# Transposes of the identity into a free PSUM bank at eight places in a decoder block

### What does this kernel compute?

```python
def _L0_attn_ref(x, wq, wk, wv, wo, q_scale, k_scale):
    q, k, v = (einsum('bse,ehd->bshd', x, w) for w in (wq, wk, wv))
    attn = softmax(einsum('bqhd,bkhd->bhqk', rms_norm(q, q_scale), rms_norm(k, k_scale)))
    return einsum('bqhd,hde->bqe', einsum('bhqk,bkhd->bqhd', attn, v), wo)
...
x = x + _L0_attn_ref(_layernorm(x), ...)                   # 16 heads of 128
x = x + _L0_xattn_ref(_layernorm(x), ctx_2048, ...)        # retention, 4 heads, then a gate
x = x + _L0_ffn_ref(_layernorm(x), ...)                    # 16 experts, top 4, and a shared one
```

### What does the change do?

A helper issues a number of 128x128 transposes of the identity into a PSUM bank that nothing reads until it is written again. It is called at eight places: twice in the last attention round (20 each; the first call waits until the last values have left the bank), after the first two flips of attention (28) and after its second projection (24), at the start of the retention block (36) and after its normed rows are flipped (16), after the first two gates of mix (44), and ahead of the first expert step (46). Nothing else differs.

```diff
+def keep_busy(nc, bank, ident, count):
+    for _ in range(count):
+        nc.tensor.transpose(bank[:, 0:P], ident[:, :], ident[:, :])
...
                     turn(i, k, 0)
+                if not more:
+                    pe.wait_ge(v_ready, 2 * i + 2)
+                    keep_busy(nc, bank[0], ident, 20)
                 flip_probs(i, 0)
...
                 if more:
                     project(j, 5, new)
+                else:
+                    keep_busy(nc, bank[0], ident, 20)
                 weigh(i, 3)
...
                 first_flip(0)
                 first_flip(1)
+                keep_busy(nc, bank[3], ident, 28)
                 pe.wait_ge(first_lo, 2)
...
                         first_flip(3)
+                    if n == 1:
+                        keep_busy(nc, bank[3], ident, 24)
                 pe.wait_ge(first_lo, 4)
...
                 def first():
+                    keep_busy(nc, bank[7], ident, 36)
                     keys(0, 0)
                     keys(0, 1)
                     ln_flips()
+                    keep_busy(nc, bank[7], ident, 16)
                     keys(0, 2)
...
                 gate(0, 1)
+                keep_busy(nc, out_bank[0], ident, 44)
                 flip(0, 0)
...
+            keep_busy(nc, down_bank[0], ident, 46)
             runs(pe, step, lambda n: n == RANK_STEP)
```

### What did one profiled run look like?

How to read it: one execution, slowest core, us unless ns; L and a number is a source line. 1 busy time by engine, 2 the same in 40 slices (tenths; PEclk the granted TensorE clock), 3 DMA queues, 4 the chain that set the end, 5 groups by cost and what they waited for, 6 DMA issues and landing times. The chain is left out here.

```text
span 2303.4 us, 38297 instructions
## 1 busy us (share of the span) xinstructions
PE 2174.9 (94%) x13202; PEld 1917.7 (83%) x13202; DVE 1385.9 (60%) x2533; ACT 991.9 (43%) x2080; POOL 487.3 (21%) x474
## 2 busy tenths in 40 slices
PE   5999999999999999998687979999999999999998
PEld 4888888887888887887476759999999999999997
DVE  5666665556655566666366745425666666666466
ACT  3444444445444454444362221214666566665111
POOL 1222232223222222232123400740000000000451
PEclk9999999999999999999798989999999999999999
DMA  5233232222322121111433442755888888888675
GB/s 223 98 108 100 95 108 73 73 73 74 110 73 73 58 69 55 64 46 54 126 117 111 155 151 92 288 209 162 292 275 267 283 274 276 271 280 272 222 242 197
DMA packets 194883, 356.43 MB, mean 155 GB/s; under 512 B 9857, under 2 KB 128769, under 8 KB 184961
## 3 DMA queue, kind: packets, MB, share of 16 engines
q1 hardware_dynamic: 184576, 322.01, 43.0%
q0 software_dynamic: 10240, 33.56, 4.2%
HBM read 255.92 MB, written 91.23 MB: 151 GB/s over the span
## 5 line engine op out<-in xcount | busy, mean ns | idle before, releaser
L80 PE MATMUL attn_bank<-weights_w,weights_xt 128*128 128x512 f32 x768 | 310.1, 404 | 14.3 <-DVE attn_qk L675 5.0
L81 PE MATMUL attn_bank<-weights_w,weights_xt 128*128 128x512 f32 x768 | 303.8, 396 | 0.0
L82 PE MATMUL attn_bank<-weights_w,weights_xt 128*128 128x512 f32 x768 | 303.1, 395 | 0.0
L903 POOL TENSOR_TENSOR attn_rms<-attn_sums,all_neg_half 128x4 f32<-128x4 f32 x128 | 135.8, 1061 | 746.7 <-DVE attn_sums L671 746.7
L561 ACT ACTIVATE attn_probs<-attn_bank,attn_neg_max 128x256 f32<-128x256 f32 x256 | 119.3, 471 | 300.4 <-DVE attn_neg_max L694 300.4
L80 PE MATMUL moe_gate<-moe_hT,moe_g_w 128*128 (+1 forms) x736 | 208.6, 283 | 8.2 <-DMA moe_hT<-xt_scratch 8.2
L80 PE MATMUL moe_up<-moe_hT,moe_u_w 128*128 (+1 forms) x736 | 210.1, 286 | 0.7 <-DVE moe_u_w L2384 0.7
L2191 POOL DMA_INDIRECT all_rows<-slot_out,moe_slot x64 | 68.1, 1064 | 668.2 <-DMA slot_out<-moe_y 611.0
L82 PE MATMUL moe_gate<-moe_hT,moe_g_w 128*128 (+1 forms) x736 | 208.6, 283 | 0.0
L81 PE MATMUL moe_gate<-moe_hT,moe_g_w 128*128 (+1 forms) x736 | 208.5, 283 | 0.0
L82 PE MATMUL moe_up<-moe_hT,moe_u_w 128*128 (+1 forms) x736 | 207.6, 282 | 0.0
(11 more groups left out here) (329 smaller groups left out, 5704.8 us busy)
## 6 DMA issues: line engine op xcount, KB each, us to landing
moe_d_raw<-in_w_down SPq DMA_DIRECT2D x48, 768.0 KB, 5.8
moe_g_raw<-in_w_gate SPq DMA_DIRECT2D x48, 704.0 KB, 5.8
moe_u_raw<-in_w_up SPq DMA_DIRECT2D x48, 704.0 KB, 5.6
moe_hT<-xt_scratch SPq DMA_DIRECT2D x32, 1024.0 KB, 5.9
weights_xt<-xt_scratch SPq DMA_DIRECT2D x31, 1024.0 KB, 6.4
slot_rows<-attn_zeros SPq DMA_DIRECT2D x24, 1024.0 KB, 8.6
moe_x_rows<-slot_rows SPq DMA_DIRECT2D x32, 512.0 KB, 5.8
slot_out<-moe_y SPq DMA_DIRECT2D x32, 512.0 KB, 6.5
```

The lines of the kernel that those rows point to most:

```text
L80: nc.tensor.matmul(out, a_hi, b_lo, start=start, stop=False)
L81: nc.tensor.matmul(out, a_lo, b_hi, start=False, stop=False)
L82: return nc.tensor.matmul(out, a_hi, b_hi, start=False, stop=stop)
L903: nc.gpsimd.tensor_tensor(rms[:, n, :], sums[:, n, :], neg_half[:, 0:HG], ALU.pow).then_inc(rms_ready, 1)
```

### How long did it take before?

| | us |
|---|---|
| time, median of 3 runs | 2306.51 (2306.25 to 2306.58) |
| the profiled execution's own time | 2305.17 |
| its span in the profile | 2303.4 |
| TensorE matmuls busy | 2174.9 (94%) |
| TensorE weight loads busy | 1917.7 (83%) |
| VectorE busy | 1385.9 (60%) |
| ScalarE busy | 991.9 (43%) |
| GpSimd busy | 487.3 (21%) |
| mean granted TensorE clock | 0.982 of full speed |

### Faster or slower?

New time over old: 0.9972, so close to no change.

| | us |
|---|---|
| kernel before, median of 11 runs beside the change | 2304.17 (2297.33 to 2307.93) |
| kernel after, median of 11 runs | 2298.62 (2291.56 to 2304.45) |
| ratio | 0.9972, 95% interval 0.9959 to 0.9985 |
| profiled execution after, its span | 2299.31, 2297.5 |

The change makes the kernel faster by 0.28%, which is 6.5 us of 2304 (2304.17 x 0.0028); the medians lie 5.6 us apart. Single executions of one kernel lie up to 13 us apart, so a place worth 2 us can't be read from a few times; the stages of the profiles tell more.

The account below looks back on a forecast made before the run. TensorE was taken to set the end almost everywhere, with half-speed restarts after eight waits. Gains at those places summed to 10.5 us, cut by about a third to about 7.5: 2299 us, range 2294 to 2303.5.

Parts of the forecast that it names:

- The mechanism: At eight TensorE waits, unread transposes keep the clock from restarting at half speed and add nothing to the path.
- one slow restart: After a TensorE wait, twelve projection matmuls take 4.9 us against about 2.9: about 2.0 us, mostly on the path.
- The filling behind the second projection: 24 transposes, 3.2 us in a wait of 3.99; the third projection was to gain 2.0 us.
- the round: Last attention round, fillings of 20 transposes, 2.7 us in a wait of 3.53: together 2.5 us gained.
- The 28 ahead of the first projection: Filling before the first projections, to gain 2.0 us there.
- Retention's two: Fillings at the start of retention; its first keys were to gain 1.5 us.
- The 46 ahead of the experts: Experts' start: 46 transposes, 6.2 us in a wait of 8.2, to gain 1.5 us.
- A third: Taken off 10.5 us, for freed time meeting VectorE or a DMA and the clock falling after early-ending fillings: about 7.5.
- the 44 transposes: First gates of mix: at 0.13 us each 5.9 us in a wait of 6.97, to gain 1.0 us.
- The fear that the fillings begin at half speed and outlast their waits: 28, 36 and 46 transposes outlast waits by 3 us more than the clock returns: 2309.5 us; slower by over 0.2%: 0.03.

### Why was the prediction right in its sum and wrong in its places?

The forecast was 2299 us and faster; measured were 2298.62 us, and 6.5 us of gain by the ratio against 7.5 forecast. The mechanism was right. That the sum came out so near is partly luck: the places that were priced too high and those that were priced too low offset each other.

- Main cause, as forecast: the transposes keep TensorE at the full clock through a wait, so that the product behind it doesn't restart at half speed. With one transpose at each of the eight places the kernel took 0.9998 of the time before (0.9988 to 1.0009) and the third projection 5.29 us; with the 24 in place it took 2.85 to 2.87, and the whole change 0.9972. The mean granted clock went from 0.982 to 0.990, and behind the second projection from 0.50 to 1.00. The Trainium skill says in "TensorE: Matmul & The Clock Gate" (What's actually happening): "the default state is throttled, and activity releases the throttle". These traces agree: matmuls of 0.63 us behind an empty wait, 0.39 behind a filled one.
- The step that failed: one slow restart was priced at 2.0 us, and most of it was held to lie on the path wherever it occurs. The size was about right, 2.3 us at both places where it was measured; what failed is that it lies on the path wherever it occurs. It does at two places. The filling behind the second projection (priced 2.0) saved 2.3 us there, of which 1.4 were left at the fifth projection, since that waits for VectorE; the second filling of the last attention round saved 2.3 on its output product (the round was priced 2.5). With these two fillings alone the kernel took 0.9982 of the time before (0.9969 to 0.9995), which is 4.2 us.
- Five places brought nothing that can be measured: with their fillings alone the kernel took 0.9997 (0.9988 to 1.0006), 0.7 us, although its granted clock rose as much as with the other three alone (0.985 in both, 0.981 before). Half speed that is taken off where TensorE waits next brings no time that shows. The 28 ahead of the first projection were priced at 2.0 us; that product did run at the full clock, and the second then waited 1.55 us for its weights and started at 22.45 us where it had started at 22.38. Retention's two were priced at 1.5: from the last attention matmul to the first scores 30.5, 30.5 and 31.4 us with them, 30.3 to 31.7 without. The 46 ahead of the experts were priced at 1.5: the product behind the first gate then waits for its weights (1.44 and 2.01 us in the two profiles with them), and from the router's last transposes to that product it took 19.2 and 17.0 us with them, 16.5 to 17.7 without. The first filling of the last round left the flip behind it on the same wait for GpSimd; what runs behind that flip, up to the last flip of normed rows, took 7.5 us in two of the three profiles with it and 8.3 in one, and 8.0 to 8.7 without.
- A third was taken off the sum, because some freed time would meet an engine that is no earlier and because the clock could fall again where a filling ends early. That was right in kind. Both happened: the first at the five places, the second in mix. There the length was mis-sized: the 44 transposes were priced at 5.9 us of a wait of 6.97, from 0.13 us each, but they took 0.113 us each and lasted 5.0 us of waits of 7.05 to 8.77. The step behind, from the first flip to the second, took 3.26 us in one profile and 4.83 and 4.84 in two, and 4.5 to 5.1 without a filling; with 62 transposes, which last 6.9 us, it took 3.25 in the one profile taken. With the first two and these 62 the kernel took 0.9965 (0.9951 to 0.9979), no more than with all eight. The same section of the Trainium skill says, of the start of a kernel, that the number of slow matmuls differs between runs of one kernel. Here the like shows in the middle, in three kernels with the same 44 transposes.
- The fear that the fillings begin at half speed and outlast their waits was mostly unfounded. The 28, 36 and 46 transposes, feared at 7.8, 10.1 and 12.9 us, did run partly at half speed, but took 3.84 to 5.16, 5.79 and 6.88 to 7.84 us. Only in one profile, that of the five places, did the 46 end behind the landing they filled in for, by 1.0 us (1363.25 + 6.88 against 1369.16); the next product then waited 2.01 us for its weights.
- The rest of the gain, some 2 us of 6.5, isn't settled, and the intervals are wide enough that there may be no rest. Mix gives 1.3 to 1.8 us in some executions, and changes of the clock at places that nothing fills move single executions by as much. The last output of retention, behind a wait of 2.8 us that no kernel fills, took 5.3 to 5.4 us in three of eight profiles and 6.7 to 8.2 in five. In the profile after it ran at the full clock by such luck, and 1.6 us came from there.

### What carries over to other kernels?

Before filling a wait, ask what waits next: in these runs a slow restart cost time only where the product behind the wait was long and its successor had all else ready. A filling should end close to the end of its wait; one that left two or three microseconds idle here worked in some executions and not in others. To learn what each of several such places is worth, compare the stages in the profiles: a dozen times of whole executions that scatter by 10 us can't tell 2 us. A higher mean granted clock doesn't tell it either, as the five places show.

### What did the runs show of the hardware that was not expected?

The clock can fall after the work has resumed. In a profile with 44 transposes in mix 2.09 us were left idle behind them, the flip that followed still ran at the full clock, and one microsecond behind the flip's start the matmuls took 0.63 us.

Where a product follows a filled wait, what was left idle and what the clock did went together. Behind the 24 after the second projection, the second 20 of the last attention round and the 62 in mix, 0.4 to 1.7 us were left idle in ten cases, and the clock stayed up through the product in all ten; so it did in six more, with 0 to 1.5 us left behind the 28 ahead of the first projection and the 36 of retention. With 2.1 to 4.6 us left idle (the second 20 once, the 44, the 16 of retention) it stayed up in one of seven (2.25 us; it fell with 2.09, 2.35, 2.57, 2.95, 3.80 and 4.55).

The rest alone doesn't decide. The output of retention behind an unfilled wait of 2.8 us ran at the full clock in three of eight profiles. Behind the first product the second one waited 1.54 or 1.55 us in three profiles with the 28: the clock stayed up in two, and fell in the one where 1.27 us had also been left idle ahead of the first product (0 and 0.56 in the other two). Behind the first 20 of the last round 1.45 us were left idle before the flip and 0.70 more before the next 128x256 matmul in all three profiles; that matmul took 0.39 and 0.38 us in two and 0.58 in one.
